# Banded projections as three F32R products, with reciprocals by TensorE, pads by GpSimd and earlier loads

## The diff under test

- The banded projections take a high and a low part of weights and tokens (F32R). The weights are split in the first norm (ScalarE, GpSimd) and written to memory; a group's load is then 1024 KB instead of 512 KB. ScalarE and GpSimd split the tokens of each batch.
- The reciprocals of the row sums are spread by matmuls against the identity; the widening copy of VectorE and two transposes per block go.
- In the full attention ScalarE writes the key strips once and GpSimd makes the two padded copies; the strips are made 2 steps earlier.
- The experts have four input buffers; `gate`, `up` and `down` of layer 0 are loaded at the end of the banded attention. Part of the zero fills moves to the second norm; activation tables are loaded at the start of blocks, and the second norm's router and bias ahead of its rows.

```diff
 def layer_norm(...)
+            for dst, src in first:
+                sp.dma_start(dst, src).then_inc(first_loaded, 16)
             for i in range(NC if plan else 0):
...
-            for dst, src in first:
-                sp.dma_start(dst, src).then_inc(first_loaded, 16)
+            if split:
+                sp.dma_start(w_raw[:], w_src).then_inc(w_loaded, 16)
...
+            for g in range(G if split else 0):
+                sp.wait_ge(w_lo_ready, g + 1)
+                sp.dma_start(w_parts[g, :, 0, :], w_hi[:, g, :].bitcast(F32)).then_inc(rest_loaded, 16)
+                sp.dma_start(w_parts[g, :, 1, :], w_lo[:, g, :].bitcast(F32)).then_inc(rest_loaded, 16)
...
+                nc.gpsimd.tensor_tensor(w_lo[:, g, :], w_raw[:, g, :], w_hi[:, g, :].bitcast(F32), ALU.subtract).then_inc(w_lo_ready, 1)
...
+            nc.scalar.preload_act_table(ACT.Sqrt)
...
+                        nc.scalar.copy(w_hi[:, i, :], w_raw[:, i, :]).then_inc(w_hi_ready, 1)
 def banded_attention(...)
-                    sp.dma_start(w_qk[:], weights[:, 0:8 * P]).then_inc(qk_loaded, 16)
+                    sp.dma_start(w_qk[:].bitcast(F32), weights[:, :, 0:8 * P]).then_inc(qk_loaded, 16)
...
+            sp.wait_ge(xn_lo_ready, ONE + 2 * B)
+            for dst, src in ahead:
+                sp.dma_start(dst, src).then_inc(ahead_loaded, 16)
...
-                nc.gpsimd.tensor_copy(xnb[:], xnT[:, bass.ds(b * S, S)]).then_inc(xnb_ready, 1)
+                for c in range(2):
+                    pool.wait_ge(xn_hi_ready, ONE + b * 2 + c + 1)
+                    alone(pool)
+                    nc.gpsimd.tensor_tensor(xn_lo[:, tokens(c)], xnT[:, bass.ds(b * S + c * CH, CH)], xn_hi[:, tokens(c)].bitcast(F32),
+                                            ALU.subtract).then_inc(xn_lo_ready, 1)
...
-                        ins = nc.tensor.matmul(banks[:, half, :], w_qk[:, at:at + P], xnb[:, tokens(c)], start=True, stop=True)
+                        for k, (part, xn) in enumerate(((0, xn_hi), (0, xn_lo), (1, xn_hi))):
+                            ins = nc.tensor.matmul(banks[:, half, :], w_qk[:, part, at:at + P], xn[:, tokens(c)], start=k == 0, stop=k == 2)
...
-                        ins = nc.tensor.matmul(banks[:, t, :], xnb[:, at * P:(at + 1) * P], w_v[:], start=True, stop=True)
+                        for k, (xn, part) in enumerate(((xn_hi, 0), (xn_hi, 1), (xn_lo, 0))):
+                            ins = nc.tensor.matmul(banks[:, t, :], xn[:, at * P:(at + 1) * P], w_v[:, part, :], start=k == 0, stop=k == 2)
...
-                        nc.tensor.transpose(ps[:, 6, 256 + pair * W:256 + (pair + 1) * W], wide[:, m % 2, pair * P:(pair + 1) * P], ident[:])
+                        for odd in range(2):
+                            nc.tensor.matmul(ps[odd * HD:(odd + 1) * HD, 6, 256 + pair * W:256 + (pair + 1) * W],
+                                             rinv[:, m % 2, 2 * pair + odd:2 * pair + odd + 1].to_broadcast([P, HD]), ident[:],
+                                             start=True, stop=True)
...
-                    nc.vector.reciprocal(rinv[:], rowsum[:, m % 4, :]).then_inc(recip_done, 1)
-                    dve.wait_ge(recip_done, ONE + b * NB + m + 1)
                     dve.wait_ge(ctx_summed, ONE + b * NB + max(m - 1, 0))
-                    nc.vector.tensor_copy(wide[:, m % 2, :].rearrange("p (h d) -> p h d", d=HD),
-                                          rinv[:, :, None].to_broadcast([P, GH, HD])).then_inc(wide_ready, 1)
+                    nc.vector.reciprocal(rinv[:, m % 2, :], rowsum[:, m % 4, :]).then_inc(recip_done, 1)
...
+                def keep_xn(batch):
+                    act.wait_ge(v_projected, ONE + batch * 2 * G)
+                    alone(act)
+                    for c in range(2):
+                        nc.scalar.copy(xn_hi[:, tokens(c)], xnT[:, bass.ds(batch * S + c * CH, CH)]).then_inc(xn_hi_ready, 1)
...
+                    if s == NB - 5 and not last:
+                        keep_xn(b + 1)
 def experts(...)
-    xt, xT = sb(name + "xt", [P, 2, RW]), sb(name + "xT", [P, 2, P])
+    xt, xT = sb(name + "xt", [P, UNROLL, RW]), sb(name + "xT", [P, 2, P])
 def full_attention(...)
-    SPREAD_AT = 9
+    SPREAD_AT = 7
...
+            def pad(line, b, k):
+                for c in range(NQC):
+                    line.wait_done(pool, ("spread", k, 1, c))
+                    alone(pool)
+                    for odd in range(2):
+                        ins = nc.gpsimd.tensor_scalar(padded[:, k % G, odd, c * CH:(c + 1) * CH],
+                                                      ks[:, k % 2, c * CH:(c + 1) * CH].bitcast(F32), strip[:, 2 + odd:3 + odd], None,
+                                                      ALU.mult)
+                    ins.then_inc(padded_ready, 1)
...
-                if kind:
-                    for odd in range(2):
-                        ins = nc.scalar.activation(padded[:, k % G, odd, at], bank, ACT.Identity, bias=strip[:, 1 + odd:2 + odd],
-                                                   scale=strip[:, 3 + odd:4 + odd])
-                else:
-                    ins = nc.scalar.activation(qs[:, k % 2, at], bank, ACT.Identity, bias=strip[:, 0:1])
-                return ins
+                return nc.scalar.activation((ks if kind else qs)[:, k % 2, at], bank, ACT.Identity, bias=strip[:, kind:kind + 1])
 def build(...)
-                   pairs(["cos0", "sin0", "mask"] + weights0), rows_in + rows_out[1:], values_out=(t["bias0"], t["wo0"]))
+                   pairs(["cos0", "sin0", "mask"]), rows_in[0:1], values_out=(t["bias0"], t["wo0"]), split=(src["qkv0"], qkv_parts))
...
+        ahead = pairs(weights0) + [(t["down0"], src["down0"])]
...
-                   plan=plans[0], rows=by_token(rows_out[0], 2))
+                   zero=rows_in[1:] + rows_out[1:], plan=plans[0], rows=by_token(rows_out[0], 2))
```

More of the change, by code:

```diff
@@ L73, in layer_norm @@
 def layer_norm(nc, name, x, xn, xnT, logits, router_w, skip_bias, ident, part, sb, ps, sem, first=(), x_dram=None, rest=(),
-               zero=(), plan=None, rows=None, values_out=None):
+               zero=(), plan=None, rows=None, values_out=None, split=None):
     NC, TC = T // CH, CH // P
@@ L94, in layer_norm @@
     bias_out, skip_ready = sem(name + "bias_out"), sem(name + "skip_ready")
+    if split:
+        w_loaded, w_hi_ready, w_lo_ready = sem(name + "w_loaded"), sem(name + "w_hi_ready"), sem(name + "w_lo_ready")
+        w_src, w_parts = split
+        w_raw, w_hi, w_lo = sb(name + "w_raw", [P, G, QKV]), sb(name + "w_hi", [P, G, QKV], F32R), sb(name + "w_lo", [P, G, QKV], F32R)
     def tiles(i, n=1):
@@ L123, in _ @@
                 nc.gpsimd.memset(zeros[:, D:D + 1].bitcast(U32), NOWHERE).then_inc(zero_ready, 1)
+            for g in range(G if split else 0):
+                pool.wait_ge(w_hi_ready, g + 1)
+                nc.gpsimd.tensor_tensor(w_lo[:, g, :], w_raw[:, g, :], w_hi[:, g, :].bitcast(F32), ALU.subtract).then_inc(w_lo_ready, 1)
         @block.vector
@@ L208, in _, with banded_attention @@
                     nc.scalar.copy(xnT[:, i * CH:(i + 1) * CH], ps[:, i % 2, :]).then_inc(xnT_ready, 1)
-    return rest_loaded, 16 * (len(rest) + len(zero))
-def banded_attention(nc, x, xnT, qkv_dram, wo, biases, cos, sin, mask, ident, scatter, sb, ps, sem, alone):
+                    if split and i < G:
+                        if i == 0:
+                            act.wait_ge(w_loaded, 16)
+                        nc.scalar.copy(w_hi[:, i, :], w_raw[:, i, :]).then_inc(w_hi_ready, 1)
+    return rest_loaded, 16 * (len(rest) + len(zero) + (2 * G if split else 0))
+def banded_attention(nc, x, xnT, qkv_parts, ahead, ahead_loaded, wo, biases, cos, sin, mask, ident, scatter, sb, ps, sem, alone):
     sem, start = count_from_one(nc, sem)
-    xnb = sb("a0_xnb", [P, S])
-    w_qk, w_v = sb("a0_w_qk", [P, 8 * P]), sb("a0_w_v", [P, GH * HD])
+    xn_hi, xn_lo = sb("a0_xn_hi", [P, S], F32R), sb("a0_xn_lo", [P, S], F32R)
+    w_qk, w_v = sb("a0_w_qk", [P, 2, 8 * P], F32R), sb("a0_w_v", [P, 2, GH * HD], F32R)
     rope = sb("a0_rope", [P, 2, 2, CH])
@@ L231, in banded_attention @@
     masked = sb("a0_masked", [P, 2, GH, 2 * W])
-    negmax, rowsum, rinv = sb("a0_negmax", [P, 2, GH]), sb("a0_rowsum", [P, 4, GH]), sb("a0_rinv", [P, GH])
+    negmax, rowsum, rinv = sb("a0_negmax", [P, 2, GH]), sb("a0_rowsum", [P, 4, GH]), sb("a0_rinv", [P, 2, GH])
     prob, probT = sb("a0_prob", [P, 2, GH, 2 * W]), sb("a0_probT", [P, 2, 2 * GH, W])
-    wide, scale, ctxT = sb("a0_wide", [P, 2, GH * HD]), sb("a0_scale", [P, 2, 2, W]), sb("a0_ctxT", [P, 2, 2, W])
-    qk_loaded, v_loaded, xnb_ready = sem("a0_qk_loaded"), sem("a0_v_loaded"), sem("a0_xnb_ready")
+    scale, ctxT = sb("a0_scale", [P, 2, 2, W]), sb("a0_ctxT", [P, 2, 2, W])
+    qk_loaded, v_loaded, xn_hi_ready, xn_lo_ready = sem("a0_qk_loaded"), sem("a0_v_loaded"), sem("a0_xn_hi_ready"), sem("a0_xn_lo_ready")
```

(76 more changed lines are left out.)

## The computation

```python
xn = _layernorm(x)
x = x + L0_attn(xn) + L0_ffn(xn)
xn = _layernorm(x)
x = x + L1_attn(xn) + L1_ffn(xn)

# L0_attn: 16 heads of 64, blocks of W = 128, each query sees a band of itself and the 128 keys before
q, k = rope(xn @ Wq.T + bq), rope(xn @ Wk.T + bk);  v = xn @ Wv.T + bv
scores = where(band, q_block @ [k_before, k_block].T / 8, -1e30)
out = softmax(scores) @ [v_before, v_block] @ Wo.T + bo
# L0_ffn: 8 experts, top 2 by softmax(xn @ Wr), silu(xn @ Wg) * (xn @ Wu) @ Wd
# L1_attn: 16 heads of 8, full attention over 1024 keys, rope, bias
# L1_ffn: 8 experts, top 1, capacity 640, relu(xn @ w1 + b1) @ w2 + b2
```

## Where the time went without the edit

| what | value |
|---|---|
| time, median of 3 runs | 2368.81 us (2368.1 to 2369.75) |
| the profiled execution, its time and its span | 2369.6 us, 2367.8 us |
| PE busy / DVE / ACT / POOL | 2018.2 / 1549.2 / 1323.1 / 548.7 us |
| 120 to 300 us (banded): PE, DVE, ACT, POOL busy of 180 us | 169.40, 144.39, 106.74, 78.80 |
| 1400 to 2050 us (full attention): PE, DVE, ACT busy of 650 us | 604.63, 505.62, 472.70 |
| 120 to 880 us: PE idle, until DVE wrote `a_wide` (L487) | 17.7 us in 16 waits |
| 940 to 1160 us (experts): PE idle, until `e_xt` was loaded | 9.1 us in 17 waits |
| 1165 to 1350 us: DVE idle at L164, until `bo` was loaded | 10.3 us in 1 wait |
| 1350 to 2130 us: PE idle at L1202, until ACT wrote `a_padded` (L1325) | 18.0 us in 28 waits |
| `down` for the experts of layer 0, 2048 KB | 7.8 us from issue to landing |

### Its profile

How to read it: one execution, slowest core, us unless ns; L and a number is a source line. 1 busy time by engine, 2 the same in 40 slices (tenths; PEclk the granted TensorE clock), 3 DMA queues, 4 the chain that set the end, 5 groups by cost and what they waited for, 6 DMA issues and landing times. The chain is left out here.

```text
span 2367.8 us, 44826 instructions
## 1 busy us (share of the span) xinstructions
PE 2018.2 (85%) x12912; PEld 1193.4 (50%) x12913; DVE 1549.2 (65%) x3503; ACT 1323.1 (56%) x3127; POOL 548.7 (23%) x587
## 2 busy tenths in 40 slices
PE   4499989998999997999634898999899999998795
PEld 3266666766767675666432333343343334333573
DVE  4578777777878773333363987877777787880343
ACT  1165555655655664555411376777677677776342
POOL 0153433433434431222205003000300120000132
PEclk6699999999999998999856699999999999999798
DMA  9210000000000001111120000000000000000213
GB/s 260 64 31 19 17 18 17 29 21 18 17 17 28 21 6 57 39 37 38 53 75 9 0 1 10 1 1 2 10 1 2 1 10 1 1 1 1 97 39 93
DMA packets 67722, 69.03 MB, mean 29 GB/s; under 512 B 8703, under 2 KB 58760, under 8 KB 66882
## 3 DMA queue, kind: packets, MB, share of 16 engines
q1 hardware_dynamic: 60546, 53.70, 8.3%
q0 software_dynamic: 6976, 12.84, 1.6%
HBM read 41.50 MB, written 26.44 MB: 29 GB/s over the span
## 5 line engine op out<-in xcount | busy, mean ns | idle before, releaser
L1262 DVE TENSOR_REDUCE a_halfmax<-ps 128x2 f32<-128x1024 f32 x512 | 601.7, 1221 | 132.2 <-PE ps L1149 130.4
L1372 ACT ACTIVATE a_probT<-ps 128x512 f32<-128x512 f32 x1024 | 544.6, 601 | 248.1 <-PE ps L1202 247.1
L1202 PE MATMUL ps<-a_qm,a_padded 64*128 64x512 f32 x1024 | 362.8, 445 | 28.4 <-ACT a_padded L1325 18.0
L537 ACT ACTIVATE a_prob<-a_masked,a_negmax 128x256 f32<-128x256 f32 (+1 forms) x512 | 249.2, 488 | 210.6 <-DVE a_negmax L468 209.2
L1202 PEld LDWEIGHTS ps<-a_qm,a_padded 64*128 64x128 f32 x1024 | 160.4, 186 | 328.3 <-ACT a_probT L1372 276.7
L1149 PE MATMUL ps<-a_padded,a_qs 64*128 64x512 f32 x1024 | 284.6, 475 | 43.6 <-DVE a_halfmax L1262 24.4
L358 PE MATMUL ps<-a_xnb,a_w_qk 128*128 128x512 f32 x512 | 255.0, 623 | 36.6 <-DMA a_w_qk<-in_qkv 19.0
L1212 PE MATMUL ps<-a_probT,a_vaug 128*32 128x512 f32 x2048 | 275.0, 609 | 0.7 <-ACT a_probT L1372 0.7
L317 POOL TENSOR_TENSOR a_qk<-a_rope 128x512 f32<-128x512 f32 x128 | 163.3, 1288 | 332.0 <-DVE a_rope L451 330.4
L809 POOL DMA_INDIRECT rows_out<-e_y,e_tag x120 | 117.2, 977 | 306.5 <-DMA rows_out<-e_y,e_tag 161.7
L468 DVE CUSTOM_DVE_ANT_0 a_masked<-ps,mask 128x256 f32<-128x256 f32 (+1 forms) x512 | 177.2, 399 | 9.7 <-PE ps L381 9.6
(11 more groups left out here) (188 smaller groups left out, 3231.4 us busy)
## 6 DMA issues: line engine op xcount, KB each, us to landing
a_w_qk<-in_qkv SPq DMA_DIRECT2D x16, 512.0 KB, 3.5
e_xt<-rows_in SPq DMA_DIRECT2D x120, 65.0 KB, 1.8
rows_in<-n_zeros SPq DMA_DIRECT2D x1, 4940.0 KB, 40.4
up<-in_up SPq DMA_DIRECT2D x2, 2048.0 KB, 14.2
down<-in_down SPq DMA_DIRECT2D x2, 2048.0 KB, 7.8
n_got<-rows_out SPq DMA_DIRECT2D x16, 256.0 KB, 5.2
rows_in<-n_zeros SPq DMA_DIRECT2D x1, 2860.0 KB, 53.1
x<-in_x SPq DMA_DIRECT2D x8, 256.0 KB, 5.6
```

The lines of the kernel that those rows point to most:

```text
L537: nc.scalar.activation(prob[:, m % 2, h, keys(m)], masked[:, m % 2, h, keys(m)], ACT.Exp, bias=negmax[:, m % 2, h:h + 1], scale=-1.0, accu ...
L1202: nc.tensor.matmul(line_bank(n), padded[rows, k % G, HEADS[i] % 2, kt * P:(kt + 1) * P], qm[rows, k % 2, qc * CH:(qc + 1) * CH], start=Tru ...
L1262: nc.vector.tensor_reduce(halfmax[:, k % 2, t, pair::2, c], banks, AX.X, ALU.max, negate=True).then_inc(dve_free, 1)
L1372: nc.scalar.activation(probT[:, u % NPB, :], line_bank(n), ACT.Exp, scale=HD1 ** -0.5).then_inc(line_free, 1)
```

## Measured

Run time went down by 4.1%.

| | before | after |
|---|---|---|
| time, median | 2368.62 us (4 runs) | 2272.16 us (4 runs, 2271.23 to 2273.95) |
| ratio, 95% interval | | 0.9586 [0.9574, 0.9598] |
| span of the profiled execution | 2367.8 us | 2272.2 us |

What follows compares the result with a forecast made beforehand. TensorE was taken to set the pace of the banded attention, where 50 us were counted; with the terms outside it, together 94 us off gave 2275 us, range 2240 to 2318.

Steps and rivals of the forecast that it cites:

- TensorE bounds the stage: Banded attention: TensorE, busy 169.4 of 180 us, sets the pace, so its saved time comes off the end if VectorE and PSUM keep up.
- The projections, 49 + 13 us: Banded attention: F32R products save 0.19 us on each of 256 projections, 49 us; 128 value products save 13 us.
- The reciprocal matmuls, 13 us given back: Banded attention: eight column-paired halves take about 0.44 us where two transposes took 0.34, giving back 13 us.
- takes away most of 18 us of waits for the widening copy: Banded attention: reciprocals by matmul remove most of the 18 us of waits for VectorE's widening copy.
- 5 for the batches: Banded attention: the longer split of tokens at each batch loses 5 us.
- some 12 for pace lost to VectorE: Banded attention: some pace is lost to VectorE; the prediction itself gave no size, the reflection says some 12 us.
- The first norm, 9 us: End of first stage: the last zero fill's issue held it for 15 us; 9 us of VectorE's 12.7 us idle should go.
- The experts of layer 0, 8 us for the row buffers: Experts: 9 us of waits for expert rows give 8 us.
- the gap ahead of the experts: Ahead of the first expert step: the 12.2 us gap loses 6 us without the load of the down weights.
- The second norm: Second norm: its 10 us wait for the bias gives 8 us.
- The full attention: Full attention: taking the padded strips off ScalarE, with 18 us of waits, gives 10 us.
- The strongest way to the other side: Banded projections: unhidden 128x128 weight loads make each 1.05 us, adding 50 us; about 2390 us with GpSimd's padding; slower 0.04.

## Afterwards

### Why the prediction was right, and which of its steps were not

**The main cause.** About half of the 96 us comes from the banded attention, which fell from 804.4 to 756.2 us, and two parts of the change make it only together: products of split operands (F32R) in place of plain F32 ones for the projections, and matmuls in place of VectorE's widening copy and two transposes for the reciprocals. TensorE sets most of the pace there, and the F32R products take 54 us of work off it (776.6 to 722.5 us busy, with everything else equal). With the plain F32 projections put back alone the kernel took 41 us more. But with the F32R projections kept and VectorE's widening copy and transposes put back, it took 34 us more. The stage takes 804.4 us with neither part, 793.5 with the F32R projections alone, 811.2 with the reciprocal matmuls alone and 756.2 with both. So F32R projections alone give 11 to 14 us in this stage, the reciprocal matmuls alone cost 4 to 7 (the ranges are what the chips can differ by), and both give 48.

**TensorE bounds the stage: right in the main.** With the third product of Q and K left out, TensorE was busy 52 us less in the stage, the stage was 44 us shorter and the kernel 49 us faster.

**The projections, 49 + 13 us: right in kind, a little large.** TensorE's busy time differs by 54 us. The price of the value products was met (0.35 us for three), that of the 512-column products was low: 0.68 to 0.75 us for three where 0.67 was reckoned.

**The reciprocal matmuls, 13 us given back: too small.** With the F32 projections in both, TensorE was busy 749.7 us with copy and transposes and 776.6 us with the matmuls: 27 us. The timeline gives 0.49 us for the eight halves against 0.34 for the two transposes, 19 us in 128 blocks. The forecast's 0.44 us was below what its own row gives: half of 16 in 1.09 us is 0.55.

**The step that failed: "takes away most of 18 us of waits for the widening copy".** It put the copy's worth down to the waits that name it, and most of these waits stayed: TensorE now waits for the reciprocal instead. From 110 to 760 us, before (us in total, times, longest):

```profile
PE ps L406 <- DVE a_wide L487: 14.4, 13, 1.2
...
PE ps L358 <- ACT a_v L528: 9.4, 11, 1.0
```

and after:

```profile
PE ps L431 <- DVE a_rinv L512: 9.2, 14, 0.7
```

The copy cost through VectorE's time instead. A copy into a buffer that nothing reads, with the matmuls kept, cost 31 us. It delays the masks behind it: ScalarE's exponentials waited 164.2 us for masks with it and 118.5 us without. With them ScalarE's copy of the values comes later, and TensorE waits for PSUM banks: 9.4 us for `a_v` and 5.1 us for the masks, both gone in the changed kernel. The wait for `a_v` is not new, as the row of the kernel before shows; it goes with the copy whichever the projections are, for with plain F32 projections and no copy it is gone too. Taking the copy away saves TensorE 20 us of idle time with plain F32 projections (54.8 to 34.6, with the matmuls put in), and 20 us beside F32R ones (53.9 to 33.7).

Why, then, does the step from copy and transposes to the matmuls lose beside plain F32 projections and gain 34 us beside F32R ones? Beside the plain ones, 27 us of added work eat the 20 us. Beside F32R ones TensorE's busy time is the same with and without the copy and transposes (723.2 and 722.5 us), and it idles 37 us less without. Part of this is the granted clock, 0.96 in the stage with the copy and transposes and 0.98 without; by an estimate from stretches of 10 us that is about 14 us. Another part is that the transposes wait for the copy itself, which the unread copy does not make anybody do: TensorE idled 70.3 us with copy and transposes and 53.9 us with the unread copy. What the clock answers to, and how the rest divides, is left open.

So two errors cancelled. The forecast had 49 us for TensorE's work, and it was 27. It had next to nothing for idle time (18 us of waits, less 5 for the batches, less some 12 for pace lost to VectorE), and 21 us of it went. The stage came to 48 us where 50 was forecast, and this agreement is luck: it proves neither term.

**The first norm, 9 us: only 3.3 us to the first projection.** The freed wait was larger than forecast, 12.4 us, but the split of the weights and the larger loads gave 9 us back: with the plain F32 projections, which have neither, the routing started at 49.3 us instead of 56.6 and the first projection at 79.8 us instead of 88.9. The forecast had no term for it. VectorE's normalisations stood still while GpSimd split (four took 8.86 us; without the split, four took 1.1 us).

**The experts of layer 0, 8 us for the row buffers: right in time, wrong in cause.** They gave 13.4 us, none of it by the buffers: with two of them the kernel was as fast. It was the line that loads ScalarE's table ahead of the loop. Before, the loop held 38 table loads, two in each turn of four steps; the forecast had no term for them. With that one line gone they came back, and all 13.4 us with them. The 9 us of waits for expert rows, on which the forecast's 8 us stood, went with the table loads: with two buffers and no loads in the loop TensorE never waited for a row, and with four buffers and the loads put back the stage took 271.4 us again. Of the rows before, two tell it, one group for each of the two loads:

```profile
L859 ACT ACT_TABLE_LOAD x19 | 24.4, 1283 | 21.8 <-PE ps L827 21.8
...
L863 ACT ACT_TABLE_LOAD x19 | 24.4, 1283 | 0.3
```

**The other terms: right within 3 us.** Without the load of the down weights the gap ahead of the experts fell from 12.2 to 7.0 us (6 forecast). The second norm lost 10.3 us, and its wait of 10.3 us for the bias is gone (8 forecast). The full attention lost 11.8 us, and 18.0 us of waits for the padded strips are gone (10 forecast). The rest, up to the end, lost 3.3 us (3 forecast). These were read from the two traces and not tried by themselves.

**The strongest way to the other side**, that 128x128 weight loads are not hidden behind F32R products and each costs 0.35 us, did not happen: from one product to the next there were 0.23 to 0.25 us.

### What to carry to other kernels

A wait that names an engine's result is not the price of the instruction that makes it. To learn that price for an engine that does not set the pace but is often busy, add the instruction with a result that nobody reads, and measure. Measure the parts of a change each alone and together: one that lost 4 to 7 us alone was worth 34 us beside another. Split such a difference into TensorE's busy and idle time and look at the granted clock before naming a cause. Count the activation table loads inside a loop before blaming the loads of its rows. Before giving GpSimd a long instruction, look what VectorE does from SBUF to SBUF at that moment.

### What the runs showed of the hardware

In this kernel VectorE's copies and scalar operations from SBUF to SBUF stood still while GpSimd added or subtracted tensors. The widening copy took between 293 and 1383 ns before, and the longest began as the first of two additions of GpSimd began that took 2.57 us together; a normalisation of 128x128 took 337 to 353 ns before and up to 2936 ns during GpSimd's 2.89 us subtractions. At 293 ns each the 128 unread copies would have been 37.5 us of VectorE; they were 73.3 us, so about half of what they took from VectorE came on top. The Trainium skill, GPSIMD Engine Reference, section "1. Specifications", says that GpSimd's SBUF interfaces are shared with VectorE, with contention for VectorE instructions in a 2-port mode or with two SBUF inputs. The trace agrees that the two engines get in each other's way; in which mode VectorE ran, no trace here shows. The widening copy's row in the kernel before (ns min/median/max):

```profile
L487 DVE COPY a_wide<-a_rinv x128: 293/522/1383, 121.6 to 893.1; 128x256 f32<-128x256 f32 x128
```

A table load took 1283 ns on ScalarE, and 38 of them (48.8 us of ScalarE, which did not set the pace) cost 13.4 us. The Trainium skill, ScalarE: Activation LUTs, section "What ACT_TABLE_LOAD costs", gives about 1283 ns for the load, as measured here.
